# Distant keys of a batch's last four attention steps: fetched by indirect DMAs instead of multiplied out of one-hot tables

**Profile.** The page is one execution under the profiler, slowest core; times in us unless marked ns, Lnnn a source line. Parts: engine busy times, 40 slices in busy tenths (PEclk is TensorE's granted clock), DMA queues, the critical chain, the costliest instruction groups (busy, mean ns, idle before and its releaser), DMA issues. The chain is left out here.

```text
span 808.7 us, 17703 instructions
## 1 busy us (share of the span) xinstructions
PE 637.5 (79%) x6901; PEld 438.1 (54%) x6901; DVE 433.3 (54%) x1389; ACT 351.0 (43%) x973; POOL 299.9 (37%) x346
## 2 busy tenths in 40 slices
PE   4569988899879899698997447997875991798970
PEld 2347655666456665466665347786763691333350
DVE  2684665748358474475554404444445337245766
ACT  2444464464554743547545103433234135524345
POOL 1349249542488423794540350001362204020003
PEclk9557996899669996699999559999995597799995
DMA  8021020010200202002000630000050000004501
GB/s 292 0 80 79 2 80 2 12 70 3 80 1 4 79 3 80 1 2 81 3 2 3 217 115 10 11 25 21 24 116 16 0 2 0 1 1 91 120 1 52
DMA packets 23449, 36.09 MB, mean 45 GB/s; under 512 B 6724, under 2 KB 15048, under 8 KB 22344
## 3 DMA queue, kind: packets, MB, share of 16 engines
q1 hardware_dynamic: 21832, 32.73, 13.4%
q0 software_dynamic: 1536, 2.23, 1.0%
HBM read 29.54 MB, written 5.28 MB: 43 GB/s over the span
## 5 line engine op out<-in xcount | busy, mean ns | idle before, releaser
L1013 POOL TENSOR_SCALAR OH<-BC,C 128x512 bf16<-128x512 bf16 x96 | 151.6, 1586 | 98.5 <-PE bank L456 84.8
L867 DVE TENSOR_TENSOR Gs<-bank,GT 128x512 f32<-128x512 f32 x96 | 66.1, 689 | 80.5 <-PE bank L456 80.2
L695 ACT ACTIVATE P<-P,mx 128x256 f32<-128x256 f32 (+1 forms) x96 | 49.2, 512 | 124.8 <-DVE mx L881 124.8
L475 PE MATMUL bank<-KL,QT 128*128 128x128 f32 (+1 forms) x256 | 55.3, 302 | 13.4 <-ACT Vg L688 10.4
L456 PE MATMUL bank<-OH,KG 128*128 128x512 bf16 x192 | 55.1, 398 | 4.8 <-DVE mx L881 4.3
L475 PEld LDWEIGHTS bank<-KL,QT 128*128 128x128 f32 x256 | 44.6, 218 | 16.6 <-ACT Vg L688 8.0
L512 PE MATMUL bank<-C,P 128*128 128x128 f32 (+1 forms) x128 | 43.8, 342 | 4.7 <-ACT P L695 4.7
L684 ACT ACTIVATE PT<-bank 128x256 f32<-128x256 f32 (+1 forms) x128 | 44.1, 344 | 4.8 <-PE bank L514 3.8
L506 PE MATMUL bank<-C,Gs 32*128 32x32 f32 x384 | 43.5, 234 | 2.8 <-ACT Vg L688 2.8
L490 PE MATMUL bank<-Gs,QT 128*32 128x128 f32 x768 | 43.2, 299 | 0.0
L881 DVE CUSTOM_DVE_ANT_0 P<-bank,C 128x256 f32<-128x256 f32 (+1 forms) x96 | 40.4, 421 | 4.4 <-PE bank L490 4.3
(11 more groups left out here) (347 smaller groups left out, 1603.7 us busy)
## 6 DMA issues: line engine op xcount, KB each, us to landing
BC<-idxd SPq DMA_DIRECT2D x8, 1536.0 KB, 6.2
GB<-gt_d SPq DMA_DIRECT2D x8, 512.0 KB, 14.5
W<-L_ffn_W SPq DMA_DIRECT2D x2, 1024.0 KB, 7.2
ys_d<-Ys SPq DMA_DIRECT2D x23, 64.0 KB, 1.5
xs_d<-zero SPq DMA_DIRECT2D x5, 256.0 KB, 7.3
XT<-x_features SPq DMA_DIRECT2D x4, 256.0 KB, 7.6
result<-X SPq DMA_DIRECT2D x4, 256.0 KB, 2.3
C<-shape_constants SPq DMA_DIRECT2D x1, 800.0 KB, 8.2
```

The costliest lines, as they stand in the source:

```text
L475: t = pe.matmul(bk[:, 0:near], rows, m.KL[:, q, s0:s0 + near], start=True, stop=True)
L695: act.activation(Pk, Pk if far else bank[RING["score", k]][:, 0:width], ACT.Exp, scale=-1.0, bias=m.mx[:, k % SLOTS["P"], 0:1], accum_out= ...
L867: v.tensor_tensor(m.Gs[:, f % SLOTS["Gs"], :].rearrange("p (t k) -> p t k", k=32), bank[RING["gather", k]][:, :].rearrange("p (t k) -> p t ...
L1013: g.tensor_scalar(m.OH[:, f % SLOTS["OH"], :], m.BC[:, b % 2, (t0 - 64) * 32:(t0 - 64) * 32 + 512], m.c("iotap")[:, few:few + 1], None, AL ...
```

**Starting point.**

| | us |
|---|---|
| median of 3 runs | 806.28 |
| profiled execution, its own time | 810.57 |
| profiled execution, span | 808.7 |
| TensorE (PE) busy in the span | 637.5 |
| VectorE (DVE) busy | 433.3 |
| ScalarE (ACT) busy | 351.0 |
| GpSimd (POOL) busy | 299.9 |

**Task.**

```python
c_kv = x @ W_dkv
I = einsum(relu(q_i @ k_i), idx_w)            # index score, [b, t, s]
I = where(local, inf, I); I = where(causal, -inf, I)
_, idx = top_k(I, 96)
key_c = (c_kv @ W_uk)[bi, idx]
value = (c_kv @ W_uv)[bi, idx]
kr_sel = (x @ W_kr)[bi, idx]                  # rows picked by rank
key_r = rotate(softplus(kr_sel), angles_k)
scores = (q_c . key_c + q_r . key_r) * scale
out = softmax(scores) @ value
```

**Modification.** For r = 12 to 15 both one-hot tables and their products go. Each pair's keys (SRC) are written to a table `kd` in memory, 512 rows of two equal halves of 64 columns. A new piece `ix` brings the ranks into a layout of one row number per partition. GpSimd issues four indirect DMAs a fetched step, each of 128 rows of 512 bytes, spread over the turns: one in each turn, beginning four turns before the batch; the first batch's are bunched, up to three a turn. TensorE transposes the four fetched blocks into the bank where the products would have stood. The value product reads the fetched rows as they are, so the four turning transposes and the copy to Vg go for these steps. The key parts KG, KS, KZ and KT, the rank broadcast and the copies that fill them cover the first half of the keys only.

```diff
+FETCH_FROM = 12
+AHEAD_FETCH = 4
+def fetches():
+    out = {k: [] for k in range(NSTEP)}
+    per = 4 * (16 - FETCH_FROM)
+    for b in range(B):
+        for n in range(per):
+            even = 16 * b + 16 * n // per - AHEAD_FETCH
+            out[max(even, 1 + n // 3)].append((STEP_OF[b, FETCH_FROM + n // 4], n % 4))
+    return out
...
 def sp_attention(sp, s, m, a, f0, x, const):
...
+        if o == 0:
+            sp.wait_ge(s["prep_dve"], DVE_AT[p, ("parts", 1), 0])
+            for n in range(2):
+                sp.dma_start(m.kd[p][:, 64 * n:64 * n + 64].rearrange("(i t) f -> t i f", t=128),
+                             m.SRC[:, :, :]).then_inc(s["g_kd"], 16)
...
+        elif what == "ix":
+            o = x[1]
+            pe.wait_ge(*by_dve(p, ("top", o, 3)))
...
+            each = m.identb[:, :].rearrange("p (g t) -> p t g", t=4)
+            for y in range(4):
+                t = pe.matmul(bk[32 * y:32 * y + 32, 0:32], m.IXb[:, o, :], each[:, y, :], start=True, stop=True)
...
     def gather(k):
...
+        if k in FETCHED:
+            n = FETCHED[k]
+            sem, turns = n % FETCH_SEMS, n // FETCH_SEMS
+            pe.wait_ge(s[f"g_k{sem}"], 64 * (turns + 1))
+            take(at)
+            for j in range(4):
+                t = pe.transpose(bk[:, 128 * j:128 * j + 128], m.G[:, n % SLOTS["G"], j, :], ident)
+            t.then_inc(s["gath"], 1)
+            freed[at] = s["gs"], f + 1
+            return
...
-        if 192 <= t0 < 224:
-            terms += [(m.KT[:, q, 2 * o + 1, :], hot2)]
-        elif t0 >= 224:
-            terms += [(m.KS[:, q, 2 * o + 1, :], hot2), (m.KZ[:, q, 2 * o + 1, :], hot2)]
...
     def value(k):
...
+        elif far:
+            Vg = m.G[:, FETCHED[k] % SLOTS["G"], :, 32:64]
...
 def pool_attention(g, s, m):
...
+    def fetch(k, j):
+        b, r = STEPS[k]
+        n = FETCHED[k]
+        if j == 0:
+            if r == FETCH_FROM:
+                if b % 2 == 0:
+                    g.wait_ge(s["g_kd"], 32 * (b // 2 + 1))
+                g.wait_ge(s["prep_dve"], DVE_AT[b // 2, ("ix", b % 2), 0])
+            if n >= FETCH_SEMS:
+                g.wait_ge(s[f"g_k{n % FETCH_SEMS}"], 64 * (n // FETCH_SEMS))
+            if n >= SLOTS["G"]:
+                g.wait_ge(s["val"], list(FETCHED)[n - SLOTS["G"]] + 1)
+        at = 4 * (r - 8) + j
+        g.indirect_dma_start(m.G[:, n % SLOTS["G"], j, :], None, m.kd[b // 2], bass.IndirectOffsetOnAxis(m.IXu[:, b, at:at + 1], 0)).then_inc(
+            s[f"g_k{n % FETCH_SEMS}"], 16)
...
     for k in range(TURNS):
         if k + AHEAD_OH < NSTEP:
             one_hot(k + AHEAD_OH)
+        for step, j in FETCH_AT.get(k, ()):
+            fetch(step, j)
         for p, x in PIECES[k]:
             piece(p, x)
```

More of the change, by code:

```diff
@@ L112 @@
         FAR[_k] = len(FAR)
-FAR_STEP = list(FAR)
 STEP_OF = {br: k for k, br in enumerate(STEPS)}
+FETCH_FROM = 12
+HOT, FETCHED = {}, {}
+for _k in FAR:
+    _kind = FETCHED if STEPS[_k][1] >= FETCH_FROM else HOT
+    _kind[_k] = len(_kind)
+HOT_STEP = list(HOT)
 LAST = 8
@@ L129, in first_pieces @@
         both += side[n:n + 1] + main[n:n + 1]
-    before = both + [("keep", 0), ("parts", 0), ("parts", 1)]
-    after = [("vw", 0), ("vw", 1), ("rotv", 1, 0), ("rotv", 1, 1)] + top_pieces(1) + [("keep", 1)]
-    after += [("rotv", 2, 0), ("rotv", 2, 1), ("turn", 1, 0), ("turn", 1, 1), ("rotv", 3, 0), ("rotv", 3, 1)]
+    before = both + [("parts", 0), ("parts", 1)]
+    after = [("vw", 0), ("ix", 0), ("vw", 1), ("rotv", 1, 0), ("rotv", 1, 1)] + top_pieces(1)
+    after += [("rotv", 2, 0), ("rotv", 2, 1), ("turn", 1, 0), ("turn", 1, 1), ("ix", 1), ("rotv", 3, 0), ("rotv", 3, 1)]
     after += [("turn", 2, 0), ("turn", 2, 1), ("turn", 3, 0), ("turn", 3, 1)]
@@ L137, in later_pieces @@
 def later_pieces():
-    out = [("ki",), ("qi",)] + top_pieces(2) + top_pieces(0) + [("keep", 0), ("cq",), ("kv",)]
-    out += [("q", i) for i in range(4)] + [("abs",), ("exp",), ("soft",), ("parts", 0), ("parts", 1), ("kt",)] + 3 * [("rest",)]
+    out = [("ki",), ("qi",)] + top_pieces(2) + top_pieces(0) + [("cq",), ("kv",)]
+    out += [("q", i) for i in range(4)] + [("ix", 0), ("abs",), ("exp",), ("soft",), ("parts", 0), ("parts", 1), ("kt",)] + 3 * [("rest",)]
     out += [("kl",), ("rotg", 0), ("rotv", 1, 0), ("rotv", 1, 1), ("turn", 0, 0), ("turn", 0, 1)] + top_pieces(1)
-    out += [("keep", 1), ("rotg", 2), ("turn", 1, 0), ("turn", 1, 1), ("rotv", 3, 0), ("rotv", 3, 1)]
+    out += [("rotg", 2), ("turn", 1, 0), ("turn", 1, 1), ("ix", 1), ("rotv", 3, 0), ("rotv", 3, 1)]
     return out + [("turn", 2, 0), ("turn", 2, 1), ("turn", 3, 0), ("turn", 3, 1)]
@@ L181 @@
 PE_AT = raised(lambda x: {"ki": 1, "qi": 2, "mm": 2, "cq": 1, "kv": 1, "q": 1, "kl": 2, "turn": 1, "vw": 1, "route": 1, "logit": 1,
-                          "xt": 1, "out": 1}.get(x[0], 0), 2)
+                          "xt": 1, "out": 1, "ix": 1}.get(x[0], 0), 2)
 ACT_AT = raised(lambda x: {"ki": 1, "qi": 1, "mm": 2, "kv": 2, "q": 1, "abs": 1, "exp": 1, "soft": 1, "kl": 2, "turn": 1,
@@ L185 @@
 DVE_AT = raised(lambda x: {"qi": 1, "sum": x[-1], "top": int(x[-1] == 3), "cq": 1, "q": 1, "soft": 1, "parts": x[-1], "rotv": x[-1],
-                           "vw": 1, "route": 1}.get(x[0], 0), 2)
+                           "vw": 1, "route": 1, "ix": 1}.get(x[0], 0), 2)
 def prep_bank(p, x, i=0):
@@ L197, in ring_banks @@
     for k in range(TURNS):
-        for what, x, runs in (("turn", k, k - 3 in FAR or 0 <= k - 5 < NSTEP), ("score", k - 3, True), ("gather", k - 1, k - 1 in FAR),
+        for what, x, runs in (("turn", k, k - 3 in HOT or 0 <= k - 5 < NSTEP), ("score", k - 3, True), ("gather", k - 1, k - 1 in FAR),
                               ("heads", k - 8, k % 4 == 3)):
@@ L218, with attention_memory @@
 AHEAD_OH = 3
-SLOTS = {"OH": 6, "OH2": 3, "Gs": 4, "Vg": 5, "P": 4, "PT": 3}
-def attention_memory(nc, ctx, m, idxd):
+SLOTS = {"OH": 6, "G": 6, "Gs": 4, "Vg": 5, "P": 4, "PT": 3}
+FETCH_SEMS = SLOTS["G"] // 2
+AHEAD_FETCH = 4
[7 more added lines that the diff above has]
+    return out
+FETCH_AT = fetches()
+RANKS = 32 * 16 * (FETCH_FROM - 4)
+def attention_memory(nc, ctx, m, idxd, kd):
     def sb(name, shape, dt=F32):
         return ctx.enter_context(nc.sbuf_tensor(name, shape, dt))
-    m.idxd = idxd
+    m.idxd, m.kd = idxd, kd
     m.WP = WP = sb("WP", [128, PACK_COLS])
@@ L241, in attention_memory @@
     m.AB, m.M = sb("AB", [128, 4, 288]), sb("M", [128, 4, 288])
-    m.SRC, m.RS, m.R2 = sb("SRC", [128, 4, 64]), sb("RS", [128, 4, 64]), sb("R2", [128, 4, 64])
+    m.SRC, m.RS, m.R2 = sb("SRC", [128, 4, 64]), sb("RS", [128, 2, 64]), sb("R2", [128, 2, 64])
     m.Qtok = sb("Qtok", [128, 4, NH, 128])
@@ L250, in attention_memory @@
     m.KL, m.KF = sb("KL", [128, 2, 512]), sb("KF", [128, 2, 2, 32])
-    m.KG, m.KS = sb("KG", [128, 2, 4, 3, 128], BF16), sb("KS", [128, 2, 4, 128], BF16)
-    m.KZ, m.KT = sb("KZ", [128, 2, 4, 128], BF16), sb("KT", [128, 2, 4, 128], BF16)
+    m.KG, m.KS = sb("KG", [128, 2, 2, 3, 128], BF16), sb("KS", [128, 2, 2, 128], BF16)
+    m.KZ, m.KT = sb("KZ", [128, 2, 2, 128], BF16), sb("KT", [128, 2, 2, 128], BF16)
     m.CK, m.CM = sb("CK", [128, 2, 4, 32]), sb("CM", [128, 2, 2, 32])
-    m.BC = sb("BC", [128, 2, 6144], BF16)
-    m.OH, m.OH2 = sb("OH", [128, SLOTS["OH"], 512], BF16), sb("OH2", [128, SLOTS["OH2"], 512], BF16)
+    m.BC, m.OH = sb("BC", [128, 2, RANKS], BF16), sb("OH", [128, SLOTS["OH"], 512], BF16)
+    m.identb, m.IXu, m.G = sb("identb", [128, 128], BF16), sb("IXu", [128, B, 32], U32), sb("G", [128, SLOTS["G"], 4, 128])
     m.Gs, m.Vg = sb("Gs", [128, SLOTS["Gs"], 512]), sb("Vg", [128, SLOTS["Vg"], 4, 32])
@@ L286, in sp_attention @@
         sp.wait_ge(s["prep_dve"], DVE_AT[p, ("top", o, 3), 0])
-        sp.dma_start(m.idxd[b, 2048:6144].rearrange("(t k) -> t k", k=32), m.IXb[:, o, :]).then_inc(s[f"g_i{o}"], 16)
         sp.dma_start(m.idxd[b, 0:2048].rearrange("(t k) -> t k", k=32), m.IXb[64 * o:64 * o + 64, 2, :]).then_inc(s[f"g_i{o}"], 16)
+        sp.dma_start(m.idxd[b, 2048:4096].rearrange("(t k) -> t k", k=32), m.IXb[0:64, o, :]).then_inc(s[f"g_i{o}"], 16)
         sp.wait_ge(s[f"g_i{o}"], 32 * (p + 1))
         if b >= 2:
-            sp.wait_ge(s["oh"], FAR[STEP_OF[b - 2, 15]] + 1)
-            sp.wait_ge(s["oh2"], 4 * (b - 1))
+            sp.wait_ge(s["oh"], HOT[STEP_OF[b - 2, FETCH_FROM - 1]] + 1)
         sp.dma_start(m.BC[:, o, :], m.idxd[b, :].partition_broadcast(128)).then_inc(s[f"g_b{o}"], 16)
+        if o == 0:
[3 more added lines that the diff above has]
+                             m.SRC[:, :, :]).then_inc(s["g_kd"], 16)
 def pe_attention(pe, s, m, bank):
@@ L389, in piece @@
             freed[prep_bank(p, x)] = by_act(p, x)
+        elif what == "ix":
+            o = x[1]
+            pe.wait_ge(*by_dve(p, ("top", o, 3)))
+            if p == 0 and o == 0:
+                pe.wait_ge(s["identb"], 1)
+            bk = fill()
```

(94 more changed lines are left out.)

**Outcome.** The edit cost 1.3% of the run time.

The kernel after takes 817.08 us (median of 4 runs, 815.76 to 819.11) beside 806.27 us before: a ratio of 1.0131 (95% interval 1.0094 to 1.0168), 10.8 us slower. The forecast was 791 us, faster. The profiled execution of before lies 4 us above its median, so the two spans, 808.7 and 814.0 us, differ by less than the medians.

What follows compares the result with a forecast made beforehand. TensorE was taken to set the pace, busy 86 to 89 of each 100 us. Saving 24 us less perhaps 2, with about two thirds of 22 us remaining, gave 15 us less: 791 us, 8 in 10 between 777 and 818.

Steps and rivals of the forecast that it cites:

- What TensorE saves: On TensorE, 100 to 400 us: about 0.75 us saved a fetched step, 24 us over 32 steps, less perhaps 2 us.
- What one fetch costs GpSimd: On GpSimd, one indirect DMA takes 0.944 us and about 0.31 us of issue, so 1.25 us.
- the load that follows from it: GpSimd from 100 to 400 us: about 251 of 300 us, second to TensorE's 263 less 18.
- The strongest way to the other side: Beside busy VectorE a fetch holds GpSimd 2 us, load some 320 of 300 us, kernel about 835 us; slower overall 0.26.
- Landing: Fetched data take 3.2 us to land, covered by fetches issued turns ahead.
- the term for the start and for bunches: GpSimd's start, 3 to 5 us, plus TensorE waits where rotations and fetches bunch; about two thirds of 22 us remain.

**Why the prediction was wrong.**

The kernel was forecast to go from 806 to 791 us and went to 817 us. The main cause: the change puts 128 indirect DMAs on GpSimd, which works in program order, and two of the eight batches' fetches, 32 of them, stand in front of tables and rotations that TensorE needs next. At the first batch's steps r = 4 to 10 TensorE stands, and the stretch grows from 21.3 to 36.5 us; at the same steps of the third batch it grows from 20.2 to 29.0 us. With those 32 fetches left out the kernel took 791.7 us and with none at all 789.7 us, beside 808.5 us for the kernel before, measured anew; with all of them it took 817.1 us beside 806.3 us. With the first batch's 16 fetches replaced by fills that hold GpSimd nearly as long and fetch nothing, the time was 818.3 us and the first stretch 34.7 us, where leaving them out had given 802.1 and 18.6 us: at the first batch it is GpSimd's time that costs, not the data. For the third batch the same is argued from the trace: TensorE's wait of 3.8 us there ends as a GpSimd rotation ends. That the forecast's range, 777 to 818 us, holds the result is luck: the way to a longer time that it priced, fetches of 2 us, did not happen.

- What TensorE saves. The forecast set four or five bf16 products and four turning transposes a step against four f32 transposes and counted 24 us less 2 for index pieces. That was near: with no fetches the kernel took 789.7 us beside 808.5 us, 18.8 us less, with GpSimd's 32 tables gone as well. Each new transpose was busy 0.16 us (14.8 us for 94), as forecast.
- What one fetch costs GpSimd. Forecast 1.25 us, from gathers made in a later layer; measured 1.01 us and 0.2 us of issue among the attention's other work. That step was right, and the load that follows from it near: from 100 to 400 us 222.9 us of GpSimd's work and 18.5 us of issue, 241 us, where 251 us had been counted.
- The strongest way to the other side, that a fetch takes 2 us beside a busy VectorE, did not happen: the median of all 128 is 1.03 us, the least 0.94 us, the longest 2.13 us, beside a VectorE that was busy about 60% of the time from 100 to 400 us. The Trainium skill, "DMA: Bandwidth & Descriptors", section "SWDGE vs HWDGE vs iDMA", says that GpSimd computes these descriptors in software and writes them into SBUF, where VectorE can lock it out in one of its modes; this trace shows 1 us of GpSimd per fetch, which fits the first; of the second it shows at most the few long ones, and whether VectorE was in that mode no run shows.
- Landing. Forecast as covered by fetches issued turns ahead: TensorE waited 1.8 us in all for fetched rows. Right. The Trainium skill, "Perfetto Trace Analysis", section "DMA Instruction — SWDGE (GPSIMD)", says that the profiled end of such an instruction is the end of descriptor generation and not of the data; the trace agrees, with 1.03 us for the instruction and 2.6 us to landing.
- The step that failed is the term for the start and for bunches. The forecast gave 3 to 5 us for the start, where GpSimd was to stand until the first key table is in memory and then to issue three fetches a turn, and about 7 us, a third of the saving, for both together; measured were 15.3 us in the first batch and 8.9 us at the third. At the start GpSimd did not stand for the key table (the first fetch waited 0.2 us). The load had been averaged over 100 to 400 us. The first batch lies ahead of that, and there GpSimd had been busy 20.8 of 21.3 us already before the change: it had nothing to give, and whatever was added had to come out as time.
- At the third batch it was not the window that was full but the lead that went. Before, GpSimd ended the rotation that TensorE needs there 10.2 us ahead of VectorE's first product of that batch (r = 4); after, with 17 fetches and a wait of 2.7 us for the second pair's key table in its list since that pair's keys were ready, it ended 6.3 us behind it. Of the 84.8 us that GpSimd's one-hot tables waited for TensorE before the change, 8.6 us stand behind that rotation and the one table that follows it: they were its lead, and not free room.
- Bunching three fetches to a turn was named as the trouble, and is the smaller part of it: laid out one or two a turn, the same fetches made the first batch's stretch 33.5 us instead of 36.5 us.
- The loss at the third batch has a part that was not in the sum at all. TensorE waited 3.8 us for a rotation, and then the granted clock fell to 0.50, its lower level of 1.2 GHz: about the same work took TensorE 23.1 us of busy time at a mean clock of 0.76 instead of 18.3 us at 0.96. With the fetches of the first and the third batch left out, the clock was 1.00 and the stretch took 20.1 us.

Why the later pairs of batches show no such window was not tried. Their rotations meet fetches too, but the trace has the same rotation end 1.8 us (280.10 against 281.93 us) and 1.4 us (381.66 against 383.08 us) ahead of their r = 4 product, so that TensorE does not wait for it. GpSimd's list from the key copy to there is about as long, 55.9 and 57.1 us beside 58.3 us; TensorE comes to the third batch's r = 4 sooner, 52.0 us after the copy instead of 57.7 and 58.5 us, and the reason is open. The profiled executions differ by 8.8 us at the last batch and by 5.3 us at the end. From that batch's r = 4 to the end all seven traces take 397.9 to 402.2 us, in no order of how much was fetched, so these 3.5 us are within what scatters behind the attention.

**What to carry to other kernels.**

When work moves to an engine with room on average, look for two places: windows in which it had no room, where the new work has to be added to that window's busy time and not to the mean, and waits that are its lead over the engine it feeds, which the new work uses up. Here the same operation was almost free 96 times (2 us together) and cost about 25 us together the other 32 times, so placing a fetch, or sparing the crowded stretches from it, promises more than making it shorter; no run here tried a better place. To separate an engine's time from its data, fill the same time with something that moves nothing.

**What the hardware showed that was not expected.**

- The issue gap in front of an indirect DMA depends on what ran before it: about 0.17 us behind a one-hot table and 0.30 us behind another indirect DMA, so that a fetch between tables holds GpSimd 1.2 us and one in a row 1.25 us.
- One wait of 3.8 us on TensorE cost more than itself: in the 29 us window in which it lies, about the same work took 4.8 us more of busy time, with the granted clock at 0.50 in two places behind the wait. The second of them follows a wait of 1.7 us that stood there before the change too and was followed by no fall then.
